# Four-layer graph network: pooling product in fp32r terms, bias rows loaded as repeated rows, written-out first steps, and one score bank's mask copied by ScalarE

**Profiler page.** How to read it: one execution, slowest core, us unless ns; L and a number is a source line. 1 busy time by engine, 2 the same in 40 slices (tenths; PEclk the granted TensorE clock), 3 DMA queues, 4 the chain that set the end, 5 groups by cost and what they waited for, 6 DMA issues and landing times.

```text
span 251.7 us, 6603 instructions; the slowest of 8 cores (245.8 to 251.7 us)
## 1 busy us (share of the span) xinstructions
PE 226.9 (90%) x2379; PEld 190.6 (76%) x2379; DVE 199.1 (79%) x509; ACT 191.4 (76%) x722; POOL 139.3 (55%) x150
## 2 busy tenths in 40 slices
PE   7599999999899999999999999999999899787630
PEld 3488897788698989798979898888877688666410
DVE  0417168897977798889979996999788987898985
ACT  3328798899798979798979988897969697952330
POOL 1002807364729373917396558746695438974663
PEclk9998899999999999999999999999999999999975
DMA  6920110100010001000100100010001000011012
GB/s 144 240 86 4 42 44 1 44 0 4 0 44 3 0 4 47 0 3 0 44 0 4 46 0 3 0 44 0 5 3 42 3 0 3 3 42 44 0 42 83
DMA packets 7015, 7.04 MB, mean 28 GB/s; under 512 B 444, under 2 KB 6984, under 8 KB 6984
## 3 DMA queue, kind: packets, MB, share of 16 engines
q1 hardware_dynamic: 6984, 6.63, 8.9%
HBM read 4.53 MB, written 2.10 MB: 26 GB/s over the span
## 4 chain that ended last, share of the span: by engine, by line
PE 64%; DVE 12%; ACT 8%; POOL 6%; issue 4%; DMA 3%; SPq 1%; POOLq 0%; DVEq 0%
PE ring L354 15%; PE ring L400 9%; PE ring L425 9%; PE ring L367 7%; PE scores L390 6%; PE ring L413 5%; ACT probs L669 4%; PE scores L378 4%; POOL probs L1181 4%; DMA stage_A<-in_L_gnn_w_qkv 3%; PE ring L491 3%; PE ring L337 2%; PE ring L472 2%; ACT pT L676 1%; DVE neg_max L883 1%
## 5 line engine op out<-in xcount | busy, mean ns | idle before, releaser
L669 ACT ACTIVATE probs<-scores,neg_max 128x128 f32<-128x128 f32 x256 | 94.3, 442 | 8.7 <-DVE neg_max L883 8.7
L1181 POOL TENSOR_TENSOR probs<-probs,inv_denom 128x512 f32<-128x512 f32 x64 | 65.4, 1042 | 51.8 <-DVE inv_denom L889 51.8
L669 ACT ACTIVATION_READ_ACCUMULATOR probs<-scores,neg_max 128x1 f32 x256 | 71.6, 280 | 0.0
L883 DVE TENSOR_REDUCE neg_max<-scores 128x4 f32<-128x512 f32 x64 | 41.0, 681 | 9.3 <-PE scores L390 9.3
L676 ACT COPY pT<-ring 128x512 f32<-128x512 f32 x64 | 35.8, 620 | 9.1 <-PE ring L400 9.0
L400 PE MATMUL ring<-ident,probs 128*128 128x128 f32 x256 | 34.8, 276 | 2.7 <-POOL probs L1181 1.4
L400 PEld LDWEIGHTS ring<-ident,probs 128*128 128x128 f32 x256 | 27.9, 140 | 5.8 <-issue 2.3
L390 PEld LDWEIGHTS scores<-kT,qT 32*128 32x128 f32 x512 | 16.3, 185 | 10.8 <-issue 9.9
L390 PE MATMUL scores<-kT,qT 32*128 32x128 f32 x512 | 20.5, 287 | 0.8 <-ACT kT L654 0.7
L413 PE MATMUL ring<-pT,v 128*32 128x128 f32 x512 | 18.1, 276 | 0.5 <-ACT pT L676 0.4
L1194 POOL TENSOR_TENSOR rstd_C<-var_eps_C,minus_half 128x2 f32<-128x2 f32 (+1 forms) x9 | 6.1, 676 | 22.4 <-DVE var_eps_C L918 22.3
(11 more groups left out here) (145 smaller groups left out, 606.5 us busy)
## 6 DMA issues: line engine op xcount, KB each, us to landing
x_in_A<-in_x SPq DMA_DIRECT2D x8, 256.0 KB, 2.7
out<-result SPq DMA_DIRECT2D x7, 256.0 KB, 2.2
stage_A<-in_L_gnn_w_qkv SPq DMA_DIRECT2D x3, 256.0 KB, 4.7
stage_A<-in_L_gnn_w_proj SPq DMA_DIRECT2D x1, 256.0 KB, 8.3
stage_B<-in_L_gnn_Wq SPq DMA_DIRECT2D x1, 256.0 KB, 3.9
stage_B<-in_L_gnn_Wk SPq DMA_DIRECT2D x1, 256.0 KB, 4.2
stage_B<-in_L_gnn_Wv SPq DMA_DIRECT2D x1, 256.0 KB, 4.9
stage_B<-in_L_gnn_Wo SPq DMA_DIRECT2D x1, 256.0 KB, 5.8
```

The source lines that it names most:

```text
L669: last = nc.scalar.activation(probs[s][:, b, h, :], scores[g][:, slot * P:(slot + 1) * P], ACT.Exp, bias=neg_max[s][:, g, slot:slot + 1], ...
L883: nc.vector.tensor_reduce(neg_max[u % 2][:, g, :], scores[g][:].rearrange("p (n k) -> p n k", k=P), AX_X, ALU.max, negate=True).then_inc(m ...
L1181: tt(probs_, probs_, by, ALU.mult).then_inc(probs_ready[b * FC + c], 1)
```

**Starting point.**

- time, median of 3 runs: 252.47 us (252.46 to 252.55)
- the profiled execution: its time: 253.67 us
- the profiled execution: span of its slowest core: 251.7 us (cores 245.8 to 251.7)
- busy, share of the span: PE / DVE / ACT / POOL: 90% / 79% / 76% / 55%
- the chain that ended last, by engine: PE 64%, DVE 12%, ACT 8%, POOL 6%, DMA 3%
- mean granted TensorE clock of that core: 0.974

**Task.**

```python
# layer A: masked attention, 8 heads, with a layer norm of its own inside
qkv = (x @ w_qkv).reshape(b, n, 3, H, hd).transpose(2, 0, 3, 1, 4)
attn = softmax(where(adj == 0, -inf, einsum('bhnd,bhmd->bhnm', q, k) * scale))
o = (attn @ v) @ w_proj + b_proj
x = layernorm(x + o + (layernorm(o) * ln_gamma + ln_beta))
# layer B: attention with biases, masked by (1 - adj) * -1e9
x = layernorm(x + attention(x @ Wq + bq, x @ Wk + bk, x @ Wv + bv) @ Wo + bo)
# layer C: graph convolution with the normalised adjacency
x = layernorm(x + norm_adj @ (x @ weight) + bias)
# layer D: W1 = W2 = adj
A = einsum('od,bdn->bon', adj, x)
C = einsum('od,bdn->bon', adj, x) + b[None, :, None]
x = layernorm(x + max(relu(A[:, :, None, :] + (C - A)[:, :, :, None]), axis=-1))
```

**Patch.**

- The pooling product: a new ScalarE copy (`save_pool_hi`) rounds the normalised tile to fp32r, a new GpSimd subtraction (`save_pool_lo`) makes the remainder, and TensorE multiplies both by an fp32r `adj_T` (exact, since it holds zeros and ones) in place of one fp32 product.
- The mask of score bank 3 is copied into PSUM by ScalarE from the second unit on (`seed_scores`); the other three banks keep their matmul.
- The five bias and norm rows are loaded by DMA with 128 repeats into tiles of 128 partitions; the matmuls with ones, their saves on ScalarE, and the ones are gone. One sum of two rows moves to GpSimd (`add_b_last`), and the folded bias is saved by VectorE.
- The k and v blocks of layer A's weights have a semaphore each; before, both waited for both loads.
- The first six steps of every engine are written out in orders of their own, and the order in `step` and in the last lists is another. The pooling product moves from `u - 4` to `u - 5` in `step`, and the stores lag by one step more.

```diff
+SEEDED = range(3, 4)
-STORE_LAG = 5
+STORE_LAG = 6
-        adj_T = sb("adj_T", [P, P])
+        adj_T = sb("adj_T", [P, P], F32R)
+        pool_hi = sb("pool_hi", [P, NB, D], F32R)
+        pool_lo = sb("pool_lo", [P, NB, D], F32R)
-        weights_loaded = {name: sem(f"weights_loaded_{name}") for name in ("q_A", "kv_A", "out_A", "B", "conv")}
+        weights_loaded = {name: sem(f"weights_loaded_{name}") for name in ("q_A", "k_A", "v_A", "out_A", "B", "conv")}
         def row(name):
-            return a[name].rearrange("(o d) -> o d", o=1)
+            return a[name].rearrange("(o d) -> o d", o=1).to_broadcast([P, D])
-            for n, (name, loads) in enumerate((("q_A", 1), ("kv_A", 2), ("kv_A", 2)))
+            for n, (name, loads) in enumerate((("q_A", 1), ("k_A", 1), ("v_A", 1)))
-        steps = range(-3, last_unit - 1)
+        steps = range(3, last_unit - 1)
...
 # TensorE
                 for g in range(GROUPS):
+                    if u > 0 and g in SEEDED:
+                        continue
                     if u > 0:
                         pe.wait_ge(exp_done[g], NB * u)
                     mm(scores[g][:], ident_bf[:], mask[units[u][0]][:].rearrange("p a b -> p (a b)"),
...
                 for g in range(GROUPS):
+                    if n == 0 and u > 0 and g in SEEDED:
+                        pe.wait_ge(seeded[g], u)
                     at, rows = n * P, slice(g * HD, (g + 1) * HD)
                     last = mm(scores[g][:, at:at + P], qT[u % 2][rows, c, b, :], kT[u % 2][rows, c, b, :],
-                              start=False, stop=end)
+                              start=False, stop=end, skip_group_check=u > 0 and g in SEEDED)
...
-            def spread_rows():
-                pe.wait_ge(ones_ready, 1)
-                to, done = take_bank("rows_A", 0)
-                mm(to[:], ones[:], bias_row(0, 2), start=True, stop=True).then_inc(done, 1)
-                to, done = take_bank("rows_B", 0)
-                mm(to[:, 0:D], ones[:], bias_row(0), start=True, stop=False)
-                mm(to[:, 0:D], ones[:], bias_row(2), start=False, stop=True)
-                mm(to[:, D:], ones[:], bias_row(3), start=True, stop=True).then_inc(done, 1)
...
             def pool_product(u, part=0):
-                pe.wait_ge(normed["C"], p + 1 + part)
+                pe.wait_ge(pool_hi_ready, p + 1 + part)
                 to, done = take_bank("pool", u, part)
                 cols = columns(u, part, D)
-                mm(to[:, cols], adj_T[:], flat(x_in("D", p))[:, cols], start=True, stop=True).then_inc(done, 1)
-
+                mm(to[:, cols], adj_T[:], flat(pool_hi)[:, cols], start=True, stop=False)
+                pe.wait_ge(pool_lo_ready, p + 1 + part)
+                mm(to[:, cols], adj_T[:], flat(pool_lo)[:, cols], start=False, stop=True).then_inc(done, 1)
+
+            transpose_input(0)
+            project(0, 0, "q")
+            project(0, 1, "k")
+            score_mask(0)
+            score(0, 0)
...
 # SyncE
-            for dst, src in const_loads:
+            for dst, src in column_loads:
                 sp.dma_start(dst, src).then_inc(const_loaded, 16)
+            for dst, name, of in row_loads[:3]:
+                sp.dma_start(dst[:], row(name)).then_inc(rows_loaded[of], 16)
             for src, dst, _, _, name, _ in weight_blocks[BLOCKS_A:]:
                 sp.dma_start(dst, src).then_inc(weights_loaded[name], 16)
+            for dst, name, of in row_loads[3:]:
+                sp.dma_start(dst[:], row(name)).then_inc(rows_loaded[of], 16)
...
 # ScalarE
+            def seed_scores(u, g):
+                if u == 0:
+                    return
+                act.wait_ge(exp_done[g], NB * u)
+                nc.scalar.copy(scores[g][:], mask[units[u][0]][:].rearrange("p a b -> p (a b)")).then_inc(seeded[g], 1)
...
-            def save_rows():
-                act.wait_ge(*filled("rows_A", 0))
-                nc.scalar.copy(spread_A[:], bank("rows_A", 0)[:]).then_inc(emptied_sem("rows_A", 0), 1)
-                act.wait_ge(*filled("rows_B", 0))
-                nc.scalar.copy(spread_B[:], bank("rows_B", 0)[:]).then_inc(emptied_sem("rows_B", 0), 1)
...
+            def save_pool_hi(u, part=0):
+                p, cols = units[u][1], columns(u, part, D)
+                act.wait_ge(normed["C"], p + 1 + part)
+                if p:
+                    act.wait_ge(*filled("pool", unit_of["B", p - 1]))
+                    act.wait_ge(pool_lo_ready, p)
+                nc.scalar.copy(flat(pool_hi)[:, cols], flat(x_in("D", p))[:, cols]).then_inc(pool_hi_ready, 1)
...
 # VectorE
+            def save_folded():
+                dve.wait_ge(*filled("bias", 0))
+                dve.wait_ge(rows_loaded["attn"], 16)
+                tt(b_attn[:], bank("bias", 0)[:, 0:D], b_attn[:], ALU.add).then_inc(emptied_sem("bias", 0), 1)
...
 # GpSimd
+            def add_b_last():
+                pool.wait_ge(rows_loaded["A"], 16 * 2)
+                pool.wait_ge(rows_loaded["last"], 16)
+                tt(b_last[:], b_last[:], b_proj[:], ALU.add).then_inc(b_last_ready, 1)
...
+            def save_pool_lo(u, part=0):
+                p, cols = units[u][1], columns(u, part, D)
+                pool.wait_ge(pool_hi_ready, p + 1 + part)
+                tt(flat(pool_lo)[:, cols], flat(x_in("D", p))[:, cols], flat(pool_hi)[:, cols].bitcast(F32), ALU.subtract
+                   ).then_inc(pool_lo_ready, 1)
```

More of the change, by code:

```diff
@@ L176, in gnn_kernel @@
         setup_pow = sem("setup_pow")
-        ones_ready = sem("ones_ready")
+        rows_loaded = {name: sem(f"rows_loaded_{name}") for name in ("A", "last", "attn", "conv")}
+        b_last_ready = sem("b_last_ready")
         x_loaded = [sem(f"x_loaded{n}") for n in range(2)]
@@ L267, in gnn_kernel @@
         ]
-        def bias_row(first, end=None):
-            return bias_rows[:, first * D:(end or first + 1) * D]
+        row_loads = [(b_proj, "L0_gnn_b_proj", "A"), (b_last, "L0_gnn_ln_beta", "last"), (gamma, "L0_gnn_ln_gamma", "A"),
+                     (b_attn, "L1_gnn_bo", "attn"), (b_conv, "L2_gnn_bias", "conv")]
         w_qkv = chunked("L0_gnn_w_qkv")
@@ new lines, in pool_product @@
+                mm(to[:, cols], adj_T[:], flat(pool_lo)[:, cols], start=False, stop=True).then_inc(done, 1)
[4 more added lines that the diff above has]
+            score(0, 0)
+            score(0, 1)
+            score(0, 2)
+            transpose_input(1)
+            score(0, 3)
+            spread_columns()
+            transpose_graph()
+            project_v(0)
+            project(1, 1, "k")
+            project(1, 0, "q")
@@ new lines, in _ @@
+            project_v(1)
+            probs_transpose(0, 0)
+            transpose_input(2)
+            score_mask(1)
+            score(1, 0)
+            probs_transpose(0, 1)
+            score(1, 1)
+            score(1, 2)
+            score(1, 3)
+            probs_transpose(0, 2)
+            probs_transpose(0, 3)
+            values(0)
+            project(2, 0, "q")
+            output(0)
+            project(2, 1, "k")
+            project_v(2)
+            score_mask(2)
+            probs_transpose(1, 1)
@@ L494, in step @@
+            probs_transpose(1, 0)
+            score(2, 0)
+            score(2, 1)
+            score(2, 2)
+            score(2, 3)
+            probs_transpose(1, 2)
+            probs_transpose(1, 3)
+            values(1)
+            fold_bias()
+            transpose_input(3)
+            output(1)
             def step(u):
                 if is_unit(u, "B"): project(u, 0, "q")
+                if is_unit(u, "A"): project(u, 1, "k")
+                if is_unit(u, "B"): project_v(u)
+                if is_unit(u, "B"): project(u, 1, "k")
+                if is_unit(u, "A"): project_v(u)
+                if is_unit(u, "A"): score_mask(u)
@@ new lines, in _ @@
+            save_columns()
+            exps(0, 0, 3)
+            exps(0, 0, 1)
+            save_v(0)
+            exps(0, 0, 0)
+            exps(0, 1, 0)
+            exps(0, 0, 2)
+            exps(0, 1, 1)
+            save_k(1)
+            exps(0, 1, 3)
+            exps(0, 1, 2)
+            seed_scores(1, 3)
+            save_q(1)
+            split_weights(BLOCKS_A, BLOCKS_A + 1)
+            input_hi(2)
+            save_v(1)
+            save_probs(0, 0)
+            save_probs(0, 1)
@@ new lines, in _ @@
+            save_probs(0, 2)
+            save_probs(0, 3)
+            exps(1, 0, 0)
+            heads_hi(0)
+            exps(1, 0, 1)
+            exps(1, 0, 3)
+            exps(1, 0, 2)
+            exps(1, 1, 1)
+            exps(1, 1, 0)
+            exps(1, 1, 2)
+            save_q(2)
+            split_weights(BLOCKS_A + 1, BLOCKS_A + 2)
+            exps(1, 1, 3)
+            seed_scores(0, 3)
+            save_k(2)
+            seed_scores(2, 3)
+            save_probs(1, 0)
+            save_v(2)
@@ new lines, in _ @@
+            split_weights(BLOCKS_A + 2, BLOCKS_A + 3)
```

(81 more changed lines are left out.)

456 lines of the change are left out of this document (219 added, 237 removed).

**After the run.** The changed kernel takes 249.17 us (runs of 249.15, 249.17 and 249.21), the kernel before 252.47 (252.46, 252.47, 252.55, and a fourth run of 254.40): 3.3 us less, a ratio of medians of 0.9869. The profiled executions are 4.5 us apart (253.67 and 249.17) and their slowest cores 4.3 us (251.7 and 247.4).

A forecast was written before the change was run, and what follows sets the result against it. TensorE was taken to bound the kernel outside start and end. Masks 3.2, pooling 3.2 and rows 2.9 us won, plus 1 at the start, less 3.5 and 0.8: net 6 us, 246.5 us, 8 in 10 between 241.5 and 251.5.

The forecast's parts named there:

- The mask copies and the pooling terms: Middle, TensorE: 15 masks fewer win 3.2 us, cheaper pooling products for 8 pairs together win 3.2 us.
- The charge of 3.5 us: Middle: ScalarE goes from 87% to about 97% busy, so it and TensorE wait for each other, costing 3.5 us.
- the sum: Whole kernel: gains of 9.3 us and 1 us, less 3.5 and 0.8 us, net 6 us less, giving 246.5 us.
- The reading behind it: 100 to 140 us: TensorE busy for all 40 us, so it bounds the kernel outside its start and end.
- The start: Start: about 2.9 us go with the row-spreading products, and k no longer waiting for v's load wins an estimated 1 us.
- k's own semaphore: Start, where weights hold the chain for 8.12 us: k no longer waits for v's load, an estimated 1 us won.
- The 2.9 us for the repeated rows: TensorE's products that spread the rows, and the one in the folded bias, go: about 2.9 us won.
- The end: End: a rounding and a subtraction ahead of each last product, against a product at most 0.6 us shorter: 0.8 us more.
- The way to the other side: ScalarE becomes the bound, exponentials late, its 13 us more cost more than the 10 won: about 254 us; slower given 0.10.

**Why the prediction was right on the direction, near on the size, and wrong on the source.**

The time fell from 252.47 to 249.17 us, as forecast, to within the range of 241.5 to 251.5, but by 3.3 us and not by 6. The main cause of what was won is the new order of the calls, with the written-out first steps: with the mask copy and the fp32r pooling both taken out of the changed kernel it still took 248.2 us, 0.9828 of the kernel before, where the changed kernel takes 0.9843. This is shown by taking parts out; the order alone was not put into the kernel before. The main cause of what was not won is the start of the slowest core, where TensorE waits for the input of pair 2. Below, a core's span is divided where VectorE begins the row maxima of unit 1 (its first pass over that unit's scores) and again at those of unit 15: the start, the stretch of 14 units, and the end.

- **The mask copies and the pooling terms.** The prediction had them win 6.4 us of TensorE's time, less 3.5 us for a fuller ScalarE: 2.9 net. Between the row maxima of unit 1 and those of unit 15 they give 0.8 us (173.0 us without them, 172.2 with them), and the pooling terms cost 0.4 to 0.9 us again in the end of the kernel, so that stretch and end together are only some 0.2 us shorter for the two. The cost of each was right: 0.41 us for a pooling product, by the timeline. Their number was not: four of eight products lie in the end, where TensorE isn't the bound. And the rest was given back. 14 masks of 0.215 us and four products of 0.41 us are 4.6 us less work for 0.8 us less time; from 100 to 180 us ScalarE's busy time rose from 70.0 to 76.2 of 80 us and TensorE fell from 79.6 to 78.3. The charge of 3.5 us for the two engines waiting for each other came near in size (3.8 of 4.6 were lost); that it is these waits which took them is argued from the busy times and not shown.
- **The order of the calls was left out of the sum.** This is the step that failed most. The prediction priced only what was added or taken away. The new order with neither of the two parts takes 173.0 us from unit 1 to unit 15, the old one 178.3: 5.3 us of the 6.1 won there. Some of this is work that only left the stretch: one input's transposes come ahead of it (12 matmuls of that kind there instead of 8). With the rows spread by matmuls in the changed kernel, unit 1 came to its row maxima at 30.1 to 31.8 us, against 24.9 to 30.9 in the kernel before, in the median 2.2 us later; so the new order also takes something back ahead of the stretch. It acts most in the first half: unit 1 to 7 takes 75.6 us in the old order and 72.8 in the new one with both parts undone, unit 7 to 13 79.0 and 77.2. TensorE's idle time from 40 to 80 us on core 1 fell from 2.0 to 0.5 us, and the bias row's product left this stretch (with the rows spread by matmuls again it takes 0.3 to 0.4 us more, 172.5 to 172.7 us). Which calls give the rest stays open: the two places where the old order leaves TensorE's load queue idle before the score products (8.1 us in 160) were mended in the old order, and the stretch shrank by only 0.4 to 0.6 us (251.76 and 252.05 us), since the idle time came back at other places.
- **The reading behind it**, that TensorE was busy for all of 100 to 140 us and so was the bound, is only half of a reading. Its matmul row was full in both orders (80.0 and 79.6 of 80 us), though the second did each unit in less time; the weight loads rose from 68.9 to 70.1 us. The Trainium skill, "Perfetto Trace Analysis", section "Identifying the Most-Contended Engine", calls matmul busy time a bad measure and points to the rate of useful work and to the share of the weight loads. On the share these traces agree: 86% of the time in loads before, 88% after.
- **The start.** The prediction had some 3.9 us won: 2.9 by rows that come without TensorE and an estimated 1 by k's own semaphore. On the slowest core nothing was won: its unit 1 reached the row maxima at 31.7 us against 30.9 before in the profiled executions, and by an estimate against some 29.6 in a median one, while the median core came to them some 1 us earlier. The wait that the prediction did not have is the one for an input. The cause is the load of the input of pair 2, which the new order wants sooner. It waited for a residual sum that needs the repeated rows, these landed at 19.8 us on the slowest core, and TensorE worked 2.5 us from 20 to 27 us. With a third input buffer and that load put ahead of the rows and layer B's weights, the same kernel took 244.54 us (0.9688 of the kernel before), with every core at 243.4 us or less; with the buffer, but the load still last in the queue, 247.65 us (0.9841, not clear of the changed kernel's 0.9843). The 2.9 us for the repeated rows were right on most cores: with the rows spread by matmuls again all cores started nearly as late as the slowest (30.1 to 31.8 us), the median core took 3.4 us more, and the time was 249.31 us. Part of that is not the products' own time: on all eight cores the granted clock fell to half for 3.4 us or more around them. No run parts k's semaphore from the rest; unit 0's row maxima began at 15.0 us in the median, against 16.5 before.
- **The end.** 0.8 us more was forecast; it grew by 0.8 in the median core (42.5 to 43.3 us), and with the fp32 product put back the part behind unit 15 is 0.4 to 0.9 us shorter. Right in sign and size.
- **The way to the other side**, ScalarE as the bound and about 254 us, didn't happen in the new order. The old order does lose by the copy, but in another way: the kernel before with the mask copy alone took 258.18 us, a ratio of 1.0204 (1.0142 to 1.0265), with ScalarE less full than in the changed kernel (72.4 of 80 us against 76.2), because the copy delays ScalarE's saves of q and k, for which TensorE then waited 6.2 us instead of 0.7 in 160 us. So a sum of parts had no fixed value here: the same copy costs 5.6 us in one order, right behind the exponentials, and nothing in the other, in its places there.

The sum came near by luck, because errors of opposite sign met: the order's 5.3 us were left out, 3.9 us were put in for a start that grew by some 2 us on the slowest core, and 2.9 for masks and pooling that gave 0.8.

**What to carry to other kernels.**

When a change also moves the order of the calls, price the order as a part of its own, and run the new order with the parts taken out before crediting them; work taken from a full engine was worth little here, where a second engine was close behind it (0.8 of 4.6 us), and nothing in the end, so count the instances that lie in the stretch which that engine bounds. Where the metric is the slowest core, divide every core's span into its start and its rest: if the rest is equal on all cores, the spread between them lies in the start, and a wait for an early load is the first thing to look for there. A load that the first steps need belongs at the front of its queue.

**What the runs showed of the hardware that was not expected.**

- The same loads land at very different times on the eight cores: GpSimd's sum of two rows, which waits for three repeated rows of 128 KB each, began at 13.7 us on one core and at 19.9 us on another of the same execution.
- A stall at the start costs more than its wait. On the slowest core TensorE's waits between 21 and 26 us were 2.5 us for the input and 2.0 us for GpSimd's scalings, the granted clock fell to half (1.2 GHz) for 6.8 us from 24.3 us on, and unit 1 was 5.8 us behind core 1, which itself waited 1.0 us for that input and kept the full clock. The Trainium skill, "TensorE: Matmul & The Clock Gate", section "What's actually happening", says that activity releases the throttle and that idleness is the throttled state; the trace agrees: on core 6 the clock was 0.81 from 20 to 27 us with TensorE busy for 2.5 us, and 1.00 with 6.6 us busy when the input came early.
- The clock also fell where TensorE's matmul row was full or nearly so. In the kernel before, core 5 was granted half the clock from 23.6 to 27.0 us (0.76 over 20 to 27 us), with 7.00 of 7 us busy, and so were four other cores for 3.4 to 6.9 us between 18 and 25 us; with the rows spread by matmuls in the new order it was all eight. On each of these cores the products that spread the rows, which read one partition each, had begun 1.9 to 4.0 us ahead of it (at 19.8 us on core 5). Three cores of the kernel before ran the same products and kept the clock. With the repeated rows only cores 2 and 6 lost it between 16 and 40 us, and with the input of pair 2 early as well none did. So a full matmul row did not tell here that the clock stays.
- ScalarE's copy of the mask into PSUM took 0.59 to 0.76 us for 128x512, against 0.215 us for the matmul that it replaces.
- Idle time of TensorE's load queue before small score products (0.42 us behind the mask products, 0.76 us behind the fp32 product) mostly moved when the calls were moved: it fell from 8.1 to 2.4 us ahead of the scores in 160 us, and rose from 2.0 to 3.9 ahead of the transposes and from 0.8 to 2.7 ahead of the masks.
